# Linear attention stage: the products of two sequences issued in turn into the two column halves of TensorE

## The edit

Before, the four context products of sequence 0 were followed by those of sequence 1, both into rows 0 to 63 of the bank `kc_ps`, each with an eviction of 64x512; the outputs went to their own half each (`own(b)`), also one sequence after the other. After, each step issues the products of both sequences back to back, sequence 0 into partitions 0 to 63 (columns 0 to 63 of the array), sequence 1 into 64 to 127. One copy of 128x512 evicts both contexts. `G` is held twice, on both halves of the partitions, so that `mix` of sequence 1 reads partitions 64 to 127. The context pairs move to steps 8 to 11, `mix` to steps 13 and 15, all output pairs to steps 0 to 3 of the next `pair`, and VectorE's second `mixing` to the end.

```diff
-        G = sb("G", [S, H0, S])
+        G = sb("G", [P, H0, S])
-        kc = sb("kc", [S, 2, HW])
+        kc = sb("kc", [P, HW])
...
@@ VectorE, pair
                 for i in range(1, UN):
                     query_shift(t + 1, 1 - u, i)
                     query_sum(t + 1, 1 - u, i - 1)
-                    if i == 2:
-                        mixing(t, u, 0)
                     if i == 3 and ends:
                         add(t - 1)
                     if i == 6:
-                        mixing(t, u, 1)
+                        mixing(t, u, 0)
                 query_sum(t + 1, 1 - u, UN - 1)
+                mixing(t, u, 1)
...
@@ ScalarE
-            def kc_out(t, b):
-                act.wait_ge(s["kc"], t * 2 + b + 1)
-                nc.scalar.copy(kc[:, b, :], kc_ps[0:S, :]).then_inc(s["kcev"], 1)
+            def kc_out(t):
+                act.wait_ge(s["kc"], t + 1)
+                nc.scalar.copy(kc[:, :], kc_ps[:, :]).then_inc(s["kcev"], 1)
...
-                kc_out(t, 0)
                 query_exp(t + 1, 1 - u, 0)
...
                     if i == 3:
-                        kc_out(t, 1)
+                        kc_out(t)
...
@@ TensorE
-            def key_context_part(t, u, b, r):
+            def key_context(t, u, r):
                 if r == 0:
-                    pe.wait_ge(s["ktev"], at("ktev", t * UN + KC * b + KC))
-                    pe.wait_ge(s["kcev"], at("kcev", t * 2 + b))
-                mm = nc.tensor.matmul(kc_ps[0:S, :], cxt[:, u, r, S * b:S * b + S], kT[:, KC * b + r, :],
-                                      start=r == 0, stop=r == KC - 1)
+                    pe.wait_ge(s["ktev"], at("ktev", t * UN + UN))
+                    pe.wait_ge(s["kcev"], at("kcev", t))
+                for b in range(2):
+                    mm = nc.tensor.matmul(kc_ps[own(b), :], cxt[:, u, r, S * b:S * b + S], kT[:, KC * b + r, :],
+                                          start=r == 0, stop=r == KC - 1)
                 if r == KC - 1:
                     mm.then_inc(s["kc"], 1)
...
-                    mm = nc.tensor.matmul(mt_ps[:, P * r:P * r + P], kc[:, b, P * r:P * r + P],
-                                          G[:, 2 * r:2 * r + 2, :].rearrange("p h m -> p (h m)"), start=True, stop=True)
+                    mm = nc.tensor.matmul(mt_ps[:, P * r:P * r + P], kc[own(b), P * r:P * r + P],
+                                          G[own(b), 2 * r:2 * r + 2, :].rearrange("p h m -> p (h m)"), start=True, stop=True)
...
-            def output(t, b, r):
+            def output(t, r):
+
                 if r == 0:
-                    pe.wait_ge(s["mtev"], at("mtev", t * 4 + b * 2 + 2))
-                    pe.wait_ge(s["qdev"], at("qdev", t * UN + KC * b + KC))
+                    pe.wait_ge(s["mtev"], at("mtev", t * 4 + 4))
+                    pe.wait_ge(s["qdev"], at("qdev", t * UN + UN))
                     pe.wait_ge(s["added"], at("added", t))
-                mm = nc.tensor.matmul(out_ps[own(b), :], M[:, KC * b + r, :], qT[:, KC * b + r, :],
-                                      start=r == 0, stop=r == KC - 1)
-                if b and r == KC - 1:
+                for b in range(2):
+                    mm = nc.tensor.matmul(out_ps[own(b), :], M[:, KC * b + r, :], qT[:, KC * b + r, :],
+                                          start=r == 0, stop=r == KC - 1)
+                if r == KC - 1:
                     mm.then_inc(s["out"], 1)
...
@@ TensorE, pair
                         if i < KC:
-                            output(t - 1, 1, i)
+                            output(t - 1, i)
...
-                    if KC <= i < KC + UN:
-                        key_context_part(t, u, (i - KC) // KC, i % KC)
-                    if i == UN + 1:
+                    if UN <= i < UN + KC:
+                        key_context(t, u, i - UN)
+                    if i == UN + 5:
                         mix(t, 0)
-                    if i == UN + 5:
+                    if i == UN + 7:
                         mix(t, 1)
-                    if i >= 2 * UN - KC:
-                        output(t, 0, i - 2 * UN + KC)
```

More of the change, by code:

```diff
@@ L1654, in _ @@
                 for u in range(2):
-                    sp.wait_ge(s["kc"], (it * 2 + u) * 2 + 2)
+                    sp.wait_ge(s["kc"], it * 2 + u + 1)
                     load(it * 2 + u + 2, u)
@@ L1845, in _ @@
             act.wait_ge(s["gmm"], 1)
-            nc.scalar.copy(G[:, :, :], mt_ps[0:S, :].rearrange("p (h m) -> p h m", h=H0)).then_inc(s["g"], 1)
+            nc.scalar.copy(G[:, :, :], mt_ps[:, :].rearrange("p (h m) -> p h m", h=H0)).then_inc(s["g"], 1)
             def context_rounded(t, u):
@@ L1915, in Bpart @@
                     keys_out(t, i)
-                    if i == 4:
-                        kc_out(t, 0)
-                kc_out(t, 1)
+                kc_out(t)
                 for i in range(UN):
@@ L1930, in _ @@
             for h in range(H0):
-                mm = nc.tensor.matmul(mt_ps[0:S, S * h:S * h + S], wv[:, h, :], wo[:, h, :], start=True, stop=True)
+                for b in range(2):
+                    mm = nc.tensor.matmul(mt_ps[own(b), S * h:S * h + S], wv[:, h, :], wo[:, h, :], start=True, stop=True)
             mm.then_inc(s["gmm"], 1)
@@ L1984, in transpose_queries @@
                 tr.then_inc(s["tq"], 1)
-            def key_context(t, u, b):
-                for r in range(KC):
-                    key_context_part(t, u, b, r)
-            def key_context_part(t, u, b, r):
+            def key_context(t, u, r):
                 if r == 0:
-                    pe.wait_ge(s["ktev"], at("ktev", t * UN + KC * b + KC))
-                    pe.wait_ge(s["kcev"], at("kcev", t * 2 + b))
-                mm = nc.tensor.matmul(kc_ps[0:S, :], cxt[:, u, r, S * b:S * b + S], kT[:, KC * b + r, :],
-                                      start=r == 0, stop=r == KC - 1)
+                    pe.wait_ge(s["ktev"], at("ktev", t * UN + UN))
[3 more added lines that the diff above has]
+                                          start=r == 0, stop=r == KC - 1)
                 if r == KC - 1:
@@ L2000, in mix @@
             def mix(t, b):
-                pe.wait_ge(s["kcev"], at("kcev", t * 2 + b + 1))
+                pe.wait_ge(s["kcev"], at("kcev", t + 1))
                 pe.wait_ge(s["mtev"], at("mtev", t * 4 + b * 2))
                 for r in range(KC):
-                    mm = nc.tensor.matmul(mt_ps[:, P * r:P * r + P], kc[:, b, P * r:P * r + P],
-                                          G[:, 2 * r:2 * r + 2, :].rearrange("p h m -> p (h m)"), start=True, stop=True)
+                    mm = nc.tensor.matmul(mt_ps[:, P * r:P * r + P], kc[own(b), P * r:P * r + P],
+                                          G[own(b), 2 * r:2 * r + 2, :].rearrange("p h m -> p (h m)"), start=True, stop=True)
                 mm.then_inc(s["mt"], 1)
-            def output(t, b, r):
+            def output(t, r):
                 if r == 0:
-                    pe.wait_ge(s["mtev"], at("mtev", t * 4 + b * 2 + 2))
-                    pe.wait_ge(s["qdev"], at("qdev", t * UN + KC * b + KC))
+                    pe.wait_ge(s["mtev"], at("mtev", t * 4 + 4))
+                    pe.wait_ge(s["qdev"], at("qdev", t * UN + UN))
                     pe.wait_ge(s["added"], at("added", t))
-                mm = nc.tensor.matmul(out_ps[own(b), :], M[:, KC * b + r, :], qT[:, KC * b + r, :],
-                                      start=r == 0, stop=r == KC - 1)
-                if b and r == KC - 1:
+                for b in range(2):
+                    mm = nc.tensor.matmul(out_ps[own(b), :], M[:, KC * b + r, :], qT[:, KC * b + r, :],
+                                          start=r == 0, stop=r == KC - 1)
+                if r == KC - 1:
                     mm.then_inc(s["out"], 1)
-            def outputs(t, b):
-                for r in range(KC):
-                    output(t, b, r)
             def positions_out(t):
@@ L2063, in pair @@
                             back(t - 1)
-                    if KC <= i < KC + UN:
-                        key_context_part(t, u, (i - KC) // KC, i % KC)
-                    if i == UN + 1:
+                    if UN <= i < UN + KC:
+                        key_context(t, u, i - UN)
+                    if i == UN + 5:
                         mix(t, 0)
-                    if i == UN + 5:
+                    if i == UN + 7:
                         mix(t, 1)
-                    if i >= 2 * UN - KC:
-                        output(t, 0, i - 2 * UN + KC)
             def Bpart(t, u):
-                outputs(t - 1, 1)
+                for r in range(KC):
+                    output(t - 1, r)
                 positions_out(t - 1)
@@ L2078, in Bpart @@
                     transpose_keys(t, u, i)
-                    if i == 4:
-                        key_context(t, u, 0)
-                key_context(t, u, 1)
+                for r in range(KC):
+                    key_context(t, u, r)
                 mix(t, 0)
```

(4 more changed lines are left out.)

## The program it belongs to

```python
q = einsum('oc,bcn->bon', Wq, x);  kv = einsum('oc,bcn->bon', Wkv, context)
k, v = split(kv, 2, axis=1)
q = softmax(split_heads(q), axis=-2) * scale      # over the 64 of a head
k = softmax(split_heads(k), axis=-1)              # over the 512 of n
ctx = einsum('bhdn,bhen->bhde', k, v)
out = einsum('bhde,bhdn->bhen', ctx, q)
out = einsum('oc,bcn->bon', Wout, out) + b_out
return (out - mean(out, axis=1)) * rsqrt(var(out, axis=1) + 1e-05) * g
```

## The kernel as it stood

| | |
|---|---|
| median of three runs | 3827.22 us (3825.28 to 3828.12) |
| span of the profiled execution | 3835.5 us |
| TensorE matmuls busy | 3421.5 us, 89% |
| VectorE busy | 2030.5 us, 53% |
| ScalarE busy | 1240.1 us, 32% |
| context products (L1995) | 256 instructions, median 593 ns, 497.5 to 1092.0 us |
| output products (L2013) | 256 instructions, median 593 ns, 516.0 to 1104.4 us |
| granted TensorE clock, 497 to 1000 us | 1.00 of full speed |

### Its profile

The page is one execution under the profiler, slowest core; times in us unless marked ns, Lnnn a source line. Parts: engine busy times, 40 slices in busy tenths (PEclk is TensorE's granted clock), DMA queues, the critical chain, the costliest instruction groups (busy, mean ns, idle before and its releaser), DMA issues. The chain is left out here.

```text
span 3835.5 us, 51359 instructions
## 1 busy us (share of the span) xinstructions
PE 3421.5 (89%) x16992; PEld 2625.8 (68%) x16992; DVE 2030.5 (53%) x3313; ACT 1240.1 (32%) x2647; POOL 1025.9 (27%) x793
## 2 busy tenths in 40 slices
PE   5999789999967869999999999968699999999977
PEld 4888544444436558887888888756588888888744
DVE  6444488888736544455544554454544444444453
ACT  2222255555522112333332332311223333333311
POOL 1333123333310223133232323223422221222120
PEclk8999899999988979999999999989799999999966
DMA  4333400000001011111111111000211111111001
GB/s 139 98 97 95 133 12 16 11 11 16 11 6 66 36 42 33 43 36 46 36 30 44 36 46 31 19 9 3 61 36 55 46 36 54 46 45 45 14 15 44
DMA packets 168740, 162.92 MB, mean 42 GB/s; under 512 B 10576, under 2 KB 142288, under 8 KB 162144
## 3 DMA queue, kind: packets, MB, share of 16 engines
q1 hardware_dynamic: 168672, 162.07, 13.8%
HBM read 123.24 MB, written 38.80 MB: 42 GB/s over the span
## 5 line engine op out<-in xcount | busy, mean ns | idle before, releaser
L843 DVE TENSOR_TENSOR X<-X,at_ps_wo 128x512 f32<-128x512 f32 x256 | 175.8, 687 | 813.9 <-PE at_ps_wo L731 813.9
L731 PE MATMUL at_ps_wo<-at_wo_hi,at_ot_hi 128*128 128x512 f32 x1024 | 434.0, 424 | 82.7 <-DVE at_ot_lo L831 82.7
L675 PE MATMUL at_ps_q<-at_xt_hi,at_wq_hi 128*128 128x512 f32 x1024 | 426.9, 417 | 19.0 <-POOL at_wq_lo L633 19.0
L788 ACT CAST at_ot_hi<-at_ps_pv 128x512 fp32r<-128x512 f32 x256 | 150.1, 586 | 876.6 <-PE at_ps_pv L718 876.3
L675 PE MATMUL at_ps_q<-at_xt_lo,at_wq_hi 128*128 128x512 f32 x1024 | 405.0, 396 | 0.0
L675 PE MATMUL at_ps_q<-at_xt_hi,at_wq_lo 128*128 128x512 f32 x1024 | 404.5, 395 | 0.0
L731 PE MATMUL at_ps_wo<-at_wo_hi,at_ot_lo 128*128 128x512 f32 x1024 | 404.3, 395 | 0.0
L731 PE MATMUL at_ps_wo<-at_wo_lo,at_ot_hi 128*128 128x512 f32 x1024 | 403.4, 394 | 0.0
L653 POOL TENSOR_TENSOR at_prob<-at_prob,at_rc 128x1024 f32<-128x1024 f32 x64 | 121.9, 1904 | 878.0 <-DVE at_rc L871 878.0
L695 PE MATMUL at_ps_sc<-at_k,at_q 128*128 128x64 f32 x2048 | 353.6, 278 | 1.7 <-ACT at_q L776 1.7
L695 PEld LDWEIGHTS at_ps_sc<-at_k,at_q 128*128 128x128 f32 x2048 | 306.2, 193 | 21.0 <-ACT at_q L776 2.9
(11 more groups left out here) (274 smaller groups left out, 7022.3 us busy)
## 6 DMA issues: line engine op xcount, KB each, us to landing
at_v_raw<-v_scratch SPq DMA_DIRECT2D x256, 128.0 KB, 3.0
v_scratch<-kv_vsb SPq DMA_DIRECT2D x32, 512.0 KB, 3.6
kT_scratch<-kv_kts SPq DMA_DIRECT2D x32, 512.0 KB, 4.1
at_wq_raw<-wq_dram SPq DMA_DIRECT2D x16, 1024.0 KB, 5.0
at_k<-kT_scratch SPq DMA_DIRECT2D x64, 256.0 KB, 2.7
at_wo_raw<-wo_dram SPq DMA_DIRECT2D x16, 1024.0 KB, 5.4
kv_kts<-wkv_dram SPq DMA_DIRECT2D x4, 1024.0 KB, 5.8
kv_ct<-ctxT_dram SPq DMA_DIRECT2D x16, 256.0 KB, 4.4
```

The lines of the kernel that those rows point to most:

```text
L675: mm = nc.tensor.matmul(q_ps[h % 2][:, :, :], w[:, r, h, :], x[:, r, 512 * (j % SLOTS):512 * (j % SLOTS) + 512], start=r == 0 and i == 0, ...
L731: mm = nc.tensor.matmul(wo_ps[:, :], x[:, t % 2, h, :], w[:, h, :], start=h == 0 and i == 0, stop=h == GROUP - 1 and i == 2)
L788: nc.scalar.copy(by_sequence(ot_hi, t), pv_of_tile).then_inc(s["othi"], 1)
L843: nc.vector.tensor_tensor(tile, tile, wo_ps[:, :], ALU.add).then_inc(s["xacc"], 1)
```

## Forecast, written ahead of the run

It took TensorE as nearly full (35.0 of 37.3 us per tile), VectorE close behind (30.1). Savings of 3.2 us over 14 steady tiles, 45 us, plus 1.8 and 3.65 in the last, about 50 together, gave 3777 us, range 3760 to 3800.

## Measured

Run time went down by 1.1%.

| | before | after |
|---|---|---|
| median of the timed runs | 3827.67 us (4 runs) | 3788.19 us (4 runs, 3784.93 to 3789.67) |
| ratio | 1 | 0.9891, 95% interval [0.9877, 0.9905] |
| span of the profiled execution | 3835.5 us | 3788.0 us |

The account below looks back on a forecast made before the run.

Parts of the forecast that it names:

- Issued in turn, all should overlap: Context and output products of the two sequences, issued alternately, run on both array halves at once; a pair's steps are 0.43 us.
- TensorE loses some 8 us per tile: Per steady tile, overlapping the paired context and output products takes some 8 us off TensorE's work.
- some four: At the stage's end in the old kernel, the array was said to look some four instructions ahead.
- Most of that isn't paid out: Of TensorE's some 8 us per tile, most doesn't shorten the kernel, as VectorE and ScalarE limit; 3.2 us remain.
- VectorE can give 1.2 us of each tile in the query part: VectorE, busy 17.60 of 18.76 us of the query half, gives about 0.6 us there and 0.6 at the seam.
- Without ScalarE's waits for the transposes: In the key half ScalarE's 0.79 and 1.22 us waits for TensorE's transposes go, saving 2.0 us; ScalarE then sets the pace.
- 3.2 us per tile: Total saving per steady tile: 2.0 us in the key half plus 1.2 from VectorE in query half and seam.
- The last tile was to save: In the last tile, TensorE alone saves 1.8 us in output products and 3.65 us in one group of context products.
- 45 us for 14 steady tiles: Over the stage's 14 steady tiles, 3.2 us saved per tile gives 45 us.
- The price for the other side: If halves don't overlap between full-width transposes, VectorE starves about 1 us per tile: about 3843 us; slower had chance 0.04.

## Afterwards

### Why the prediction was nearly right, and where it was too high

The prediction was 3777 us (3760 to 3800); 3788.2 us was measured. It forecast 50 us off, 39.5 came: 35.2 in the stage and 4.3 behind it.

**The main cause** is that the array works on its two column halves at once. With all moves of the change kept and only the two products of a step put into the same half, the kernel took 3866.0 us against 3788.2: the overlap is worth 78 us, 51 of it from the output products and 26 from the context products, each put back alone. In the trace a pair of products takes 1.08 us in two halves and 1.93 us in one. What else the change does costs time: that serial kernel is 36 us slower than the kernel before (3830.1 us in the same comparison). All four context pairs stand in the first steps of the query half there, and all output pairs in the first four of the key half. The gain is the difference, 78 less 36, that is 42 against the 39.5 measured; the 2.4 us between them is how far the kernel before lies apart in the two comparisons (3830.1 and 3827.7 us).

**"Issued in turn, all should overlap": right; "TensorE loses some 8 us per tile": somewhat high.** Eight pairs per tile of 1.08 us in place of 1.93 make 6.8 us. Where the old kernel ran its last eight output instructions of one half straight into eight of the other, sixteen took 5.42 us, not 7.1 (the second half began ahead of the first's last three instructions; the prediction had some four); issued in turn sixteen took 3.65 us, as eight did. The Trainium skill, in "TensorE: Matmul & The Clock Gate", Part 3 (packing small matmuls), says that outputs in distinct column groups run concurrently and gives 2.38 times for three tiles of 32 columns; the trace agrees that they run concurrently, with 1.93 / 1.08 = 1.8 times for two tiles of 64 columns.

**"Most of that isn't paid out", and VectorE can give 1.2 us of each tile in the query part: right.** On VectorE's timeline a tile can be cut where it begins with the new keys (L1722) and with the new queries (L1732). In one tile the query part, from the second cut to the next tile's first, fell from 21.90 to 20.62 us, 1.28 us; over the steady tiles it is 1.2 us. VectorE is busy 20.06 of 20.72 us of TensorE's query half now and can't give more.

**Without ScalarE's waits for the transposes the key part was to give 2.0 us: half of it came, and this is the step that failed.** The two waits, 0.79 and 1.22 us, did go, but the key part, from the first cut to the second, fell from 16.73 to 15.80 us in one tile and by 1.0 us on average. The prediction took every duration at full clock, and the moves of the change cost that clock. In the kernel before, output products of the same tile stand between the last groups of the query half:

```profile
751.18 1.07 PE L2013 MATMUL lin_ps_out<-lin_qT,lin_M 128*64 128x512 f32 x2
...
753.24 1.07 PE L2013 MATMUL lin_ps_out<-lin_qT,lin_M 128*64 128x512 f32 x2
```

After the change they run in the next key half, and TensorE waits at the end of the query half for ScalarE's copies, which wait in turn for VectorE:

```profile
695.96 0.66 PE L1979 MATMUL lin_ps_t<-ident,lin_q 128*128 128x128 f32 x4 [1.45 <-ACT lin_qT L1875]
...
700.35 0.66 PE L1979 MATMUL lin_ps_t<-ident,lin_q 128*128 128x128 f32 x4 [1.12 <-ACT lin_qT L1875]
...
702.58 0.63 ACT L1867 ACTIVATE lin_q<-lin_q 128x512 f32<-128x512 f32 x1 [2.28 <-DVE lin_q L1734]
```

A third wait, of 1.43 us, ends with the tile, and the granted clock is 0.50 from 702.7 to 709.6 us. In that stretch the first output pair takes 1.98 us in place of 1.08. This happens without the overlap too: with the products put back into one half the clock fell at the same place, and that pair took 3.68 us. With nine unused filler products in two of those waits the granted clock was 1.00 over the steady tiles, TensorE's key half fell by 1.63 us more (15.81 to 14.18) and the period of a tile from 36.47 to 34.97 us. The prediction's 3.2 us per tile was 3.7 with the clock held up; without that it was 2.2 (38.68 to 36.47).

**The last tile was to save 1.8 us in its output products and 3.65 us in a group of context products: no gain came.** The products themselves did what was said: sixteen output instructions took 3.65 us for 5.42, one group of context products 3.65 us for two groups of as much. But from VectorE's work for the fourteenth tile's addition to the last addition of the stage it is 60.1 us before (1054.1 to 1114.2) and 60.0 after (1019.0 to 1079.0). All sixteen output instructions of the last but one tile had moved behind its second scaling into `M`: TensorE waited 2.65 us for `M` and then took 6.62 us for them, with a granted clock of 0.55 (1031 to 1038 us). In the kernel before only eight were left by then, after a wait of 0.59 us:

```profile
1065.96 3.62 PE L2013 MATMUL lin_ps_out<-lin_qT,lin_M 128*64 128x512 f32 x8 [0.59 <-issue]
```

**The sum, term by term.** The prediction had 45 us for 14 steady tiles; 28.7 came in thirteen periods and 6.4 at the start of the stage, together 10 less. It had 5.45 us for the last tile; none came. It had nothing for the later stages, and 4.3 us came from there. That part was luck, but the range doesn't hang on it: the 35.2 us of the stage alone would have given about 3792 us.

**The price for the other side, 3843 us, was low.** That was for a kernel in which the halves don't overlap between full-width transposes. With all moves kept and the overlap taken out the kernel took 3866.0 us. The price counted about 1 us of starved VectorE per tile and left out the output pairs, which also grow by 0.9 us per step in the key half, and the half clock, at which the first pair takes 3.68 us.

**What stays open.** The stage accounts for 35.2 of the 39.5 us. Behind it, where the instructions are the same, the medians leave 4.3 us and the profiled executions 12.3; the profiled one of the kernel before, 3835.5 us, was longer than any of its four timed runs (at most 3829.8 us). Of the 12.3 us, 7.9 lie in the last stage: 139.5 us from its first L1409 to the end before, at a granted clock of 0.67 in the last 140 us, and 131.6 us in both profiles after, at 0.71. The first attention takes 1161 us in both. Why the clock in the later stages differs was not settled. With the nine filler products two profiles agree that the first attention takes 10 us longer, with more stretches of lower clock; so 23.4 us saved in the stage were worth 11.5 us by the medians and 9.1 between the second profiles. What places those stretches there was not tried, nor was the filler in the serial kernel, so how much of the 36 us that the moves cost is clock stays open too.

### What to carry to other kernels

Products of 64 columns whose outputs may lie on different halves of the partitions are worth issuing in turn: here two cost what one did, also between full-width transposes. Then read what the next engine can take (here VectorE, busy for 20.06 of the 20.72 us of the query half), because the rest of the gain becomes idle time of TensorE. Look at the granted clock after such a change, not only before it: moving products out of the end of a tile left waits there, and the products behind them took nearly twice as long. The kernel was faster with unused filler products in those waits than without.

### What the runs showed of the hardware

- Filler work made the kernel faster: nine fp32r products more per tile, 3788.2 to 3776.7 us (3788.4 to 3779.2 in a second run of each), with the clock at the seam going from 0.50 to 1.00.
- TensorE doesn't start products of different halves strictly in program order. In the kernel before, eight output instructions of one half are followed in the program by eight of the other. They start 0.43 us apart in each half, the first at 1099.53 us, and the first half's last three start at 1101.72, 1102.15 and 1102.58. The second half's first starts at 1101.30, ahead of them: a slice of the timeline shows two instructions in 0.65 us there, where one takes 0.59 and two of the same half, 0.43 us apart, take 1.02. The next slice shows four running within 1.08 us, where one half alone has two:

```profile
1101.29 0.65 PE L2013 MATMUL lin_ps_out<-lin_qT,lin_M 128*64 128x512 f32 x2
...
1102.15 1.08 PE L2013 MATMUL lin_ps_out<-lin_qT,lin_M 128*64 128x512 f32 x4
```

The Trainium skill, in "TensorE: Matmul & The Clock Gate", Part 3 (the mechanism), has products strictly first in, first out in start and end; this trace disagrees, and the measurement decides.
- A change in one stage can move the time of a later one whose instructions are the same: 1161 and 1171 us for the first attention, each kernel's number repeated within 0.5 us in a second profile.
